# Scratch blocks at a 1 MB pitch instead of 4 MB, and the query bias moved from Pool into the combining sums

## The diff under test

`hS` and `wS` are declared with the quarter index outside and the block index inside: the bytes that one partition stores at once to successive blocks now lie 1 MB apart, where they lay 4 MB apart. Sizes, piece lengths and the number of transfers stay; reads of `hS` and `wS` stay contiguous blocks of 1 MB. Pool's `rect` (add the bias, clip at zero), which stood between the exponential and the features, is gone. Instead bq + 1 enters in ScalarE's copy of block 11 and, as a per-partition operand, in VectorE's sums `c22`, `c21` and `c12` of the attention pairs. The exponential takes -1 as its bias, and the features are max(min(e, 1), q + bq + 1), which equals elu + 1.

```diff
-    hS = ext("hS", [14, 4, 128, 8 * 512], "Internal", BF16)
-    wS = ext("wS", [7, 4, 128, 8 * 1024], "Internal", FP8)
+    hS = ext("hS", [4, 14, 128, 8 * 512], "Internal", BF16)
+    wS = ext("wS", [4, 7, 128, 8 * 1024], "Internal", FP8)
...
+                    e.tensor_scalar(bq1[:], bq_t[:], 1.0, None, ALU.add).then_inc(bq1_s, 1)
...
+            def join(g, k, c, bank):
+                if g >= NQ:
+                    return e.tensor_tensor(c, bank[:, :], c, ALU.add)
+                f = g + NQ if k in (1, 2) else g
+                return e.scalar_tensor_tensor(c, bank[:, :], bq1[:, f:f + 1], c,
+                                              ALU.add, ALU.add)
...
-                e.tensor_tensor(c_u3, PC[:, :], c_u3, ALU.add).then_inc(c22_s, 1)
+                join(g, 1, c_u3, PC).then_inc(c22_s, 1)
...
-                e.wait_ge(r_s, q + 1)
+                e.wait_ge(e_s, q + 1)
...
                 e.scalar_tensor_tensor(sq_t[q % 3], e_q, 1.0, CQ[k],
-                                       ALU.min, ALU.add).then_inc(sq_s, 1)
+                                       ALU.min, ALU.max).then_inc(sq_s, 1)
...
-                e.copy(c_11, PA[:, :]).then_inc(c11_s, 1)
+                e.activation(c_11, PA[:, :], AF.Identity, bias=bq1[:, g:g + 1]).then_inc(c11_s, 1)
...
-                f = g + NQ if k in (1, 2) else g
-                e.activation(e_q, CQ[k], AF.Exp, bias=bq_t[:, f:f + 1]).then_inc(e_s, 1)
+                e.activation(e_q, CQ[k], AF.Exp, bias=cneg1[:]).then_inc(e_s, 1)
...
-            def rect(g, k):
-                q = 4 * g + k
-                f = g + NQ if k in (1, 2) else g
-                e.wait_ge(e_s, q + 1)
-                e.tensor_scalar(CQ[k], CQ[k], bq_t[:, f:f + 1], 0.0,
-                                ALU.add, ALU.max).then_inc(r_s, 1)
...
-                    dst = hS[b0:b0 + nb, i // 8, :, i % 8 * 512:(i % 8 + 1) * 512]
+                    dst = hS[i // 8, b0:b0 + nb, :, i % 8 * 512:(i % 8 + 1) * 512]
...
-                dst = wS[:, k // 8, :, k % 8 * 1024:(k % 8 + 1) * 1024]
+                dst = wS[k // 8, :, :, k % 8 * 1024:(k % 8 + 1) * 1024]
...
-                    src = hS[HBLK[PROD2[pi]] * 2 + tq, kt, :, :]
+                    src = hS[kt, HBLK[PROD2[pi]] * 2 + tq, :, :]
...
-                e.dma_start(wd[i % 8], wS[WBLK[PROD2[pi]], kt, :, :]).then_inc(wd_in[i % 8], 16)
+                e.dma_start(wd[i % 8], wS[kt, WBLK[PROD2[pi]], :, :]).then_inc(wd_in[i % 8], 16)
```

More of the change, by code:

```diff
@@ L91, in build @@
         bq_t = sb("bq_tb", [128, H], F32)
+        bq1 = bq_t
+        cneg1 = sb("cneg1", [128, 1], F32)
         usc = sb("uscb", [128, HC], F32)
@@ L220, in build @@
         e_s = sem("e_s")
-        r_s = sem("r_s")
+        bq1_s = sem("bq1_s")
         sq_s = sem("sq_s")
@@ L302, in kv_sum @@
                 if st == 0:
-                    e.wait_ge(ones_s, 3)
+                    e.wait_ge(ones_s, 4)
                 for kh in range(KVH):
@@ L536, in vector_program @@
             e.memset(ceps6[:], 1e-6).then_inc(ones_s, 1)
+            e.memset(cneg1[:], -1.0).then_inc(ones_s, 1)
             ln_stats(0)
@@ L626, in c21 @@
                 e.wait_ge(u3_s, g + 1)
-                e.tensor_tensor(c_s1, PB[:, :], c_s1, ALU.add).then_inc(c21_s, 1)
+                join(g, 2, c_s1, PB).then_inc(c21_s, 1)
             def c12(g):
@@ L631, in c12 @@
                 e.wait_ge(u2_s, g + 1)
-                e.tensor_tensor(c_u2, PC[:, :], c_u2, ALU.add).then_inc(c12_s, 1)
+                join(g, 3, c_u2, PC).then_inc(c12_s, 1)
             def sq(g, k):
                 q = 4 * g + k
-                e.wait_ge(r_s, q + 1)
+                e.wait_ge(e_s, q + 1)
                 if q >= 3:
@@ L844, in copy_c11 @@
                 e.wait_ge(p_s["p2"], g + 1)
-                if g >= 1:
+                if g == 0:
+                    e.wait_ge(bq1_s, 1)
+                else:
                     e.wait_ge(sq_s, 4 * (g - 1) + 1)
-                e.copy(c_11, PA[:, :]).then_inc(c11_s, 1)
+                e.activation(c_11, PA[:, :], AF.Identity, bias=bq1[:, g:g + 1]).then_inc(c11_s, 1)
             def exp_q(g, k):
@@ L1025, in gpsimd_program @@
                     load_w(g + 1)
-                if 1 <= g <= NQ:
-                    rect(g - 1, 3)
                 if 2 <= g <= NJ + 1:
                     job_sum(g - 2, 3)
-                if g < NQ:
-                    rect(g, 0)
-                    rect(g, 1)
                 if g < NJ:
@@ L1036, in gpsimd_program @@
                     job_sum(g - 1, 0)
-                if g < NQ:
-                    rect(g, 2)
                 if 1 <= g <= NJ:
```

## What the kernel has to compute

```python
xn = _layernorm(x)                       # x: (4, 4096, 2048)
# attention, linear:
q = xn @ Wq.T + bq; k = xn @ Wk.T + bk; v = xn @ Wv.T + bv   # 16 query heads, 4 key/value heads, D = 128
sq = elu(q) + 1; sk = elu(k) + 1
kv = einsum('bhsd,bhse->bhde', sk, v)
norm = einsum('bhsd,bhd->bhs', sq, sk.sum(axis=2))
s = (einsum('bhsd,bhde->bhse', sq, kv) / (norm[..., None] + 1e-6)) @ Wo.T
# feed-forward with sign weights, 2048 -> 8192 -> 2048:
hidden = relu((xn @ sign(up_weight).T) * up_scale)
g = silu((hidden @ sign(down_weight).T) * down_scale * output_scale)
y = x + s * g
```

## Where the time went without the edit

| | |
|---|---|
| time, median of 3 runs | 3091.45 us (3074.09 to 3096.53) |
| the profiled execution | 3089.94 us, span 3088.4 us on core 1, the slowest (cores 3005.4 to 3088.4) |
| TensorE busy | 2355.5 us, 76% of the span |
| VectorE / ScalarE / Pool busy | 1083.5 / 699.3 / 575.3 us |
| mean granted TensorE clock of that core | 0.885 |
| chain that ended last | TensorE 40%, DMA 39% (stores to `hS` alone 34%) |

### One profiled run, no edit

The page is one execution under the profiler, slowest core; times in us unless marked ns, Lnnn a source line. Parts: engine busy times, 40 slices in busy tenths (PEclk is TensorE's granted clock), DMA queues, the critical chain, the costliest instruction groups (busy, mean ns, idle before and its releaser), DMA issues.

```text
span 3088.4 us, 29650 instructions; the slowest of 8 cores (3005.4 to 3088.4 us)
## 1 busy us (share of the span) xinstructions
PE 2355.5 (76%) x10880; PEld 1053.5 (34%) x10880; DVE 1083.5 (35%) x1425; ACT 699.3 (23%) x691; POOL 575.3 (19%) x527
## 2 busy tenths in 40 slices
PE   5999877775565565466456568919999999999997
PEld 2555322222222222222122223404444444444443
DVE  4787555552222122222122223314510221014244
ACT  2332444452232233223223222200001000001011
POOL 0000545542221221222122110000000110002122
PEclk8999988887887787788777789959999999999998
DMA  7333446569999999999999999895372563336653
GB/s 186 135 125 81 81 98 104 101 108 123 92 114 113 101 105 117 101 108 111 108 98 112 113 90 87 93 151 122 119 243 102 176 186 109 112 137 190 206 158 116
DMA packets 168589, 381.03 MB, mean 123 GB/s; under 512 B 11136, under 2 KB 119680, under 8 KB 151680
## 3 DMA queue, kind: packets, MB, share of 16 engines
q1 hardware_dynamic: 130080, 247.48, 47.9%
q0 software_dynamic: 37648, 131.10, 24.6%
q10 hardware_dynamic: 720, 0.57, 0.1%
HBM read 339.26 MB, written 127.93 MB: 151 GB/s over the span
## 4 chain that ended last, share of the span: by engine, by line
PE 40%; DMA 39%; DVE 8%; issue 4%; POOL 3%; ACT 3%; another core or an unknown queue 3%; DVEq 0%; SPq 0%; ACTq 0%; POOLq 0%
DMA hS<-r 34%; PE psA L472 7%; PE psB L472 7%; PE psC L472 6%; PE psM L472 4%; PE ps_k L325 4%; PE ps_v L335 3%; PE psN L472 3%; PE psB L411 2%; ACT r L896 2%; POOL r L987 2%; DVE r L639 2%; DMA y<-r 2%; PE psA L411 1%
## 5 line engine op out<-in xcount | busy, mean ns | idle before, releaser
L411 PE MATMUL psA<-r 128*128 128x512 bf16 x1280 | 367.4, 449 | 494.1 <-ACT r L841 494.1
L411 PE MATMUL psB<-r 128*128 128x512 bf16 x1920 | 455.3, 390 | 0.0
L411 PEld LDWEIGHTS psA<-r 128*128 128x128 bf16 x1280 | 140.8, 112 | 704.7 <-issue 605.5
L472 PE MATMUL psA<-r 128*128 128x512 fp8e4 (+1 forms) x1120 | 259.0, 385 | 68.0 <-DMA r<-aS 64.0
L411 PE MATMUL psC<-r 128*128 128x512 bf16 x1280 | 293.5, 382 | 6.1 <-DVE r L622 6.1
L896 ACT ACTIVATE r<-r,uscb 128x1024 bf16<-128x1024 f32 x96 | 103.3, 1137 | 762.5 <-DMA hS<-r 756.3
L411 PEld LDWEIGHTS psB<-r 128*128 128x128 bf16 x1920 | 191.6, 100 | 236.0 <-issue 20.1
L595 DVE TENSOR_TENSOR r<-r 128x1024 bf16<-128x1024 bf16 x40 | 30.1, 751 | 686.0 <-ACT r L896 684.7
L472 PE MATMUL psC<-r 128*128 128x512 fp8e4 (+1 forms) x1120 | 253.2, 379 | 2.4 <-DVE r L733 2.4
L472 PE MATMUL psB<-r 128*128 128x512 fp8e4 (+1 forms) x1120 | 253.2, 379 | 0.0
L997 POOL DMA_DIRECT2D r<-dn_pre x64 | 35.7, 559 | 816.9 <-ACT r L880 816.8
(11 more groups left out here) (116 smaller groups left out, 2563.1 us busy)
## 6 DMA issues: line engine op xcount, KB each, us to landing
r<-hS SPq DMA_DIRECT2D x56, 1024.0 KB, 5.6
hS<-r SPq DMA_DIRECT2D x32, 1536.0 KB, 38.2
r<-dn_pre POOLq DMA_DIRECT2D x64, 512.0 KB, 23.9
r<-up_pre POOLq DMA_DIRECT2D x64, 512.0 KB, 25.3
wS<-r SPq DMA_DIRECT2D x32, 896.0 KB, 29.2
r<-wS SPq DMA_DIRECT2D x28, 1024.0 KB, 8.1
r<-x_own SPq DMA_DIRECT2D x16, 1024.0 KB, 5.2
r<-x_oth SPq DMA_DIRECT2D x16, 1024.0 KB, 4.8
```

Of the source, the lines that this page charges most:

```text
L411: mm = e.matmul(CHAIN[p][:, j * 512:(j + 1) * 512], w[:, c * 128:(c + 1) * 128], x[:, c * 1024 + j * 512:c * 1024 + (j + 1) * 512], start= ...
L472: mm = e.matmul(BK[b], hr[h % 4][:, c * 512 + tt * 128:c * 512 + (tt + 1) * 128], w[:, c * 1024 + piece * 512:c * 1024 + (piece + 1) * 512 ...
```

## Measured

Faster: a run takes 20.2% less time than it did.

The kernel takes 2459 us (median); the ratio to the kernel before is 0.798, 95% interval 0.793 to 0.804. The profiled execution has a span of 2456.9 us on core 6, the slowest; the spans of the eight cores lie between 2437.9 and 2456.9 us, where they lay between 3005.4 and 3088.4.

A forecast was written before the change was run, and what follows sets the result against it. Stores to hS, slow packets at a 4 MB pitch, were taken to bound the kernel in its up-projection pairs. 3091 - 480 (hidden pairs) - 72 (bias) - 50 (aS loads) = 2489, given as 2480 us, range 2400 to 2640.

The forecast's parts named there:

- stores bound the hidden pairs, and that their packets were slow and not many: In the 32 up-projection pairs ScalarE idles 756 us for stores to hS; DMA engines are full at about 100 GB/s.
- a hidden pair would take 28 us: Up stage, with some stalls: 28 us a pair where it took 43.1, 32 x 15 = 480 us saved.
- The floor of 25.4 us: Time for 112 matmuls at the dense last stage's rate, 4407 in 998 us at a granted clock of 0.98.
- its allowance for stalls: Some stalls were allowed for in taking 28 us a hidden pair, against 25.4 us at the dense stage's rate.
- stores would land in 6 to 15 us: With 1 MB, stores to hS and wS land in some 6 to 15 us, before the relu wants its tile.
- the slow store to `wS`: The store to wS, also 4 MB apart, needs 29.2 us for 0.9 MB.
- the bias would give 72 us: Attention stage: Pool's 3.7 us step leaves the path, two to three of four a pair, 8 x 9 = 72 us.
- as cheap as forecast: The adds of the attention pairs grow only a second operand.
- the end would gain 50 us: The first aS loads queue behind the last stores: about 50 us more saved.
- The way to slower: Stores stay at 38 us through loads and eight cores, and three-operand PSUM sums outweigh the attention gain: 3130 us; slower 0.02.

## Looking back

### Why the prediction was right

The forecast was 2480 us (2400 to 2640) and the kernel takes 2459. The main cause of the gain is the pitch: the store of 1.5 MB to `hS` lands after 11.4 us instead of 38.2, the one to `wS` after 9.4 instead of 29.2, and the 32 hidden pairs (each makes two blocks of 128 hidden features) go from being bound by stores, at 43.1 us a pair, to being bound by TensorE, at 24.3. The chain of waits through them ran 81.5% through stores to `hS` before and 96% through TensorE's products after. That stage gave 549 of the 632 us between the two profiled spans.

The total came out nearer than its terms: the forecast gave the hidden pairs 69 us too little and the attention pairs and the end together 39 too much, so part of the agreement to 21 us is luck.

- **That stores bound the hidden pairs, and that their packets were slow and not many: right.** With the layout of `hS` alone changed the kernel took 0.886 of its time, and the wait of the relu that overwrites the stored tile fell from 695 to 32 us in the hidden pairs. After the whole change the DMA engines moved 183 GB/s there at 0.78 busy, where they had moved 104 while full, and the 130080 packets of the queue that carries the stores took 732 us of the engines' time instead of 1479: the same bytes and packets, each quicker. The clue was to read landing times beside busy shares: `aS`, laid out at 1 MB, took 6.0 us for the same size. That comparison was less clean than it looked, since the same store to `aS` landed after 14.9 us in the kernel after; the direct proof is the run with the layout of `hS` alone changed.

- **That a hidden pair would take 28 us: too long by 3.7.** The forecast saved 480 us there and 549 came. The floor of 25.4 us that the prediction worked out from the dense stage was nearly the whole answer; its allowance for stalls was not needed. TensorE ran 696 of 700 us. Its granted clock rose with it, from 0.81, where it paused in every pair, to 1.00, which took its busy time from 26.2 to 24.2 us a pair.

- **That stores would land in 6 to 15 us: right, 11.4 and 9.4.** In the timeline after the change a large store is issued at 1023.0 us and the relu that overwrites its tile starts at 1035.1, 12 us later, so landing time up to there costs nothing. With blocks of `hS` 2 MB apart the store took 17.9 us, and 1.5 us more a pair showed (25.8).

- **What the prediction lumped together: `hS` and `wS`.** It named the slow store to `wS` and gave it no price of its own. Alone, the new layout of `wS` took 2 to 8 us off a pair (42.4 to 40.5 and 45.8 to 37.8 on two cores), some 40 to 100 us of the span; on top of a quick `hS` it was worth some 6 us a pair (30.6 to 24.3), about 215 us in all, give or take 50. That is a difference, what is left of 0.798 after 0.886 for `hS` and 0.982 for the bias; no run changed `hS` and `wS` without the bias. With `hS` quick and `wS` slow, ScalarE waited 376 us for the stores to `wS` before it could sign the next down weights, relus stood behind that in its order, and the large store to `hS` landed after 19.5 us instead of 11.4. Two slow transfers in parallel hid each other here: the second was priced only with the first one gone.

- **That the bias would give 72 us: 56.** The forecast took two to three of a pair's four Pool steps of 3.7 us to lie on the path, 9 us in each of the eight attention pairs. The chain of the kernel before passes through two, 7.4 us a pair or 59 us in all, nearly what was measured; the count was mis-sized. Here those of one pair (start, us):

```profile
514.23 3.70 POOL r L987
517.93 1.98 POOL r L1007
520.05 2.23 POOL r L1010
523.97 3.72 POOL r L987
527.85 2.90 DVE r L639
```

With the bias moved alone the kernel took 0.982 of its time; after the whole change the attention pairs ended 56 us earlier. Hidden pairs stayed at 42.7 us with the bias alone. The sums with the bias as a further operand took 1.27 to 1.28 us instead of 1.21 to 1.22, as cheap as forecast. Pool's other work, the fp8 sums of the down weights, also slows VectorE. The timeline of an attention pair after the change (start, us, engine):

```profile
435.65 0.69 DVE L583 TENSOR_TENSOR r<-r 128x1024 bf16<-128x1024 bf16 x1
436.29 2.02 POOL L1007 TENSOR_TENSOR r<-r 128x1024 fp8e4<-128x1024 fp8e4 x1
436.45 2.42 DVE L586 TENSOR_TENSOR r<-r 128x1024 bf16<-128x1024 bf16 x1
438.45 2.28 POOL L1012 TENSOR_TENSOR r<-r 128x1024 fp8e4<-128x1024 fp8e4 x1
438.97 2.31 DVE L589 TENSOR_TENSOR r<-r 128x1024 bf16<-128x1024 bf16 x1
440.87 2.27 POOL L1015 TENSOR_TENSOR r<-r 128x1024 fp8e4<-128x1024 fp8e4 x1
441.20 3.02 DVE L650 SCALAR_TENSOR_TENSOR r<-r 128x1024 bf16<-128x1024 f32 x1
```

The same kind of bf16 sum takes 0.69 us alone (L583) and 2.4 and 2.3 us while Pool sums fp8 blocks (L586, L589); each ends 0.6 us after the Pool sum that had begun before it. The features step takes 3.02 us there against 1.22 to 1.23 elsewhere on the chain of that pair. But these collisions do not explain the missing 16 us: they were there before, on other steps. In the attention pairs the features steps took 77 us before and 48 after, the three bf16 sums of lines 583, 586 and 589 17 and 41, together 94 and 89. No run moved Pool's sums away.

- **That the end would gain 50 us, because the first loads of `aS` queue behind the last stores: 27, and the wait is for something else.** TensorE's wait for the first load of `aS` fell only from 64.0 to 43.5 us. The chain after the change, between the last pair and the first dense product:

```profile
1389.93 9.55 SPq L1112
...
1399.74 45.67 DMA r<-aS
```

The DMA engines were full in that stretch (1382 to 1446 us), but hardly with stores:

```profile
q0 software_dynamic: 2190, 7.99, 82.5%
q1 hardware_dynamic: 2002, 3.16, 16.1%
...
r<-wo_pre POOLq DMA_DIRECT2D x16, 512.0 KB, 25.1
```

Pool issues the 16 loads of the output weights just then, 8 MB that took 82.5% of the engines' time; the queue with the last stores and the first loads of `aS` took 16.1%. Before the change it was much the same (88.2% and 12.7% from 1990 to 2071 us). So the forecast named the wrong transfers, and the pitch could not take this time away. No run moved these loads.

- **The way to slower, crowding by loads and eight cores: refuted.** Loads, cores and bytes are the same after the change, and the stores land after 11.4 us.

The Trainium skill ("DMA: Bandwidth & Descriptors", "Latency and other measured facts") gives for tiles copied between HBM tensors 207 GB/s at a row pitch of 512 KiB, 164 at 2 MiB and 103 at 4 MiB, and full rate again at 4 MiB with 4 KiB of pad. Its pitch lies between the rows of successive partitions; the one changed here lies between the pieces of one partition, so the two are akin and not the same. The traces agree in order: the store, beside `wS` at 1 MB, took 35.3 us at 4 MB (on one core), 17.9 at 2 MB and 11.4 at 1 MB. They differ on the pad: 4 KB brought it to 17.4 us here, not to the 11.4 of 1 MB. The page calls its mechanism an inference, and these runs do not settle it either.

### What to carry to other kernels

When DMA engines read as full at a low rate, compare the landing times of two transfers of one size; if only the layout in DRAM differs, change the order of the dimensions before anything else, and try to keep a partition's pieces off a pitch of 4 MB. Price a stage that is freed of its wait by the next engine's busy time from a dense stage of the same kernel, and look for the second slow transfer in line, since it takes over the wait as soon as the first is gone. For a step that is taken out, count how often the chain passes through it, not how often it runs; and before a wait for a load is put down to the stores ahead of it, look at which queue's packets fill the engines in that stretch.

### What the runs showed of the hardware that was not expected

- Pitch and landing of the same 1.5 MB store of 1 KB pieces, beside `wS` at 1 MB: 35.3 us at 4 MB (one core), 25.3 at 4 MB plus 64 KB, 17.9 at 2 MB, 17.4 at 4 MB plus 4 KB, 11.4 at 1 MB. A pad of 64 KB, eight whole rows of a block, was worth less than one of 4 KB. At 1 MB, but beside `wS` at 4 MB, it took 19.5 us.
- A store whose own layout did not change got slower with the bias change: the large store to `aS` landed after 6.0 us before, 13.4 with the bias moved alone and 14.9 after the whole change. It cost next to nothing: the only wait for it is one of 6.3 us, and there was one of 6.1 before.
- In the attention pairs `wS` at 4 MB landed after 12.3 us (median) and in the hidden pairs after 30.2, with the same layout: most of its landing time was time beside the slow packets to `hS`; with `hS` at 1 MB it landed after 15.8 us. Yet with `hS` quick it still held ScalarE for 15.7 us each time.
